# A cross-attention and ternary-FFN kernel with its first phase rebuilt: split input load, a bank for each turn and Q, weight sums ahead of slot 0

### What is the reference?

```python
def attention(q, k, v, mask):
    Q, K, V = proj(q, wq, bq), proj(k, wk, bk), proj(v, wv, bv)
    scores = einsum('bhqd,bhkd->bhqk', Q, K) / sqrt(32)
    scores = where(mask == 0, 1e-09, scores)
    return merge_heads(einsum('bhqk,bhkd->bhqd', softmax(scores), V)) @ wo + bo

def weight_quant(w):                       # one scale for the whole matrix
    scale = 1.0 / clip(mean(abs(w)), 1e-05)
    return clip(round(w * scale), -1.0, 1.0) / scale

def bitlinear(x, w, b):
    return act_quant(rmsnorm(x)) @ weight_quant(w).T + b

x = x + attention(layernorm(x), ctx, ctx, mask)
x = x + bitlinear(gelu(bitlinear(layernorm(x), w1, b1)), w2, b2)
```

### What does the change do?

The first batch comes in by four transfers, each with a semaphore of its own, and its layer-norm factors are worked out for two tiles at a time; VectorE applies them to all four tiles. Each of the first turns has a bank of its own, and so has each of the first batch's four Qs; K goes to `ps_t`. `wq` is loaded ahead of `wk`, and the key projection stands between the second and the third part of the first Q. The absolute sums of all four pieces of w1, their total and the scale come ahead of slot 0. GpSimd rounds pieces 0, 2, 3, 5, 7, 4 (one at a time, piece 0 ahead of slot 0), VectorE pieces 1 and 6; before, each engine rounded four. The turns of the pieces stand in slots 2 to 5 and 9, 10, 12, 13, and loads, sums, the split of `wo` and batch 1's turns and key projection move to fitting slots.

```diff
--- before.py
+++ after.py
@@ -59,8 +59,8 @@
     for b in range(1, NB):
         base = U * (b - 1)
         if b == 1:
-            turns = {3: ("c", 0), 5: ("x", 0), 6: ("x", 1), 7: ("x", 2), 8: ("k", 0), 9: ("x", 3)}
-            proj = {5: ("k", 0), 6: ("v", 0), 10: ("q", 0), 12: ("q", 1), 13: ("q", 2), 14: ("q", 3)}
+            turns = {2: ("c", 0), 4: ("x", 0), 5: ("x", 1), 6: ("x", 2), 7: ("x", 3), 8: ("k", 0)}
+            proj = {3: ("k", 0), 6: ("v", 0), 8: ("q", 0), 10: ("q", 1), 12: ("q", 2), 14: ("q", 3)}
             stats, norm = (1, 2), (3, 3)
         else:
...
-    TURN = (0, 1, 2, 3, 6, 5, 7, 4)
-    ROUND_AT = (2, 2, 3, 3, 8, 8, 9, 9)
-    TURN_AT = (3, 4, 5, 6, 9, 10, 11, 12)
-    SUM_ACT_AT = {0: 2, 2: 4, 5: 6}
-    SUM_DVE_AT = {0: 3, 4: 5, 6: 7}
-    TOTAL_AT = {1: 0, 7: 1}
-    SCALES_AT = {2: 0, 8: 1}
-
-
-
-
-    YT = [("c", 0, 0), ("x", 0, 0), ("x", 0, 1), ("k", 0, 0), ("x", 0, 2), ("x", 0, 3)]
+    TURN = (0, 1, 2, 3, 5, 6, 7, 4)
+    TURN_AT = (2, 3, 4, 5, 9, 10, 12, 13)
+    ROUND_DVE_AT = {0: 1, 8: 6}
+    ROUND_POOL_AT = {1: (2,), 3: (3,), 7: (5,), 9: (7,), 11: (4,)}
+    ROUND_DVE = (1, 6)
+    ROUND_POOL = (0, 2, 3, 5, 7, 4)
+    SUM_ACT = (0, 2, 4, 6)
+    SUM_ACT_AT = {2: 4, 4: 6}
+    SUM_DVE_AT = {4: 7, 6: 5}
+    TOTAL_AT = 7
+    SCALES_AT = 7
+    YT = [("c", 0, 0), ("x", 0, 0), ("x", 0, 1), ("x", 0, 2), ("x", 0, 3), ("k", 0, 0)]
     FIRST = len(YT)
     AJ = [("k", 0, 0)] + [("q", 0, g) for g in range(G)]
-    Y = YT[1::2]
+    Y = [("x", 0, 0), ("k", 0, 0)]
     for n in range(NU):
         k = tile_at(n, ATT0)
         if k is not None:
...
         def turn_bank(use):
-            return ps_t if YT_N[use] < FIRST and YT_N[use] % 2 == 0 else ps_y
+            i = YT_N[use]
+            return (ps_t, ps_y, ps_z, ps_s[1], ps_s[2], ps_y)[i] if i < FIRST else ps_y
+        def q_bank(a, g):
+            return (ps_a, ps_s[3], ps_s[1], ps_s[2])[g] if a == 0 else ps_a
+        def k_bank(a):
+            return ps_t if a == 0 else ps_a
+        def ready(p):
+            if p in ROUND_DVE:
+                return "w_ready_dve", ROUND_DVE.index(p) + 1
+            return "w_ready_pool", ROUND_POOL.index(p) + 1
@@ -290,14 +308,14 @@
             def slot(n):
                 if n == 2:
+                    sp.wait_ge(s["wT_full"], 4)
+                    load_piece(6)
+                if n == 3:
+                    sp.wait_ge(s["wT_full"], 8)
+                    load_piece(7)
+                if n == 4:
                     sp.wait_ge(s["wo_split"], 1)
                     load_piece(5)
-                if n == 4:
-                    sp.wait_ge(s["wT_full"], 4)
-                    load_piece(6)
-                if n == 5:
-                    sp.wait_ge(s["wT_full"], 8)
-                    load_piece(7)
                 k = tile_at(n, YOUT0)
                 if k is not None:
@@ -323,20 +341,20 @@
                     wait(sp, "hidden_ready", b)
                     sp.dma_start(ctx_s, ctx_in[b]).then_inc(s["ctx_in"], 16)
-            sp.dma_start(xn[:], x_v[0]).then_inc(s["x_in"], 16)
+            for t in range(T):
+                sp.dma_start(xn[:, t], xt_v[0, t]).then_inc(s[f"first{t}_in"], 16)
             sp.dma_start(ctx_s, ctx_in[0]).then_inc(s["ctx_in"], 16)
-            sp.dma_start(wk_s[:], wk.rearrange("(k p) n -> p k n", p=P)).then_inc(s["wk_in"], 16)
             sp.dma_start(stage.rearrange("p (k n) -> p k n", k=KD), wq.rearrange("(k p) n -> p k n", p=P)
                          ).then_inc(s["wq_in"], 16)
+            sp.dma_start(wk_s[:], wk.rearrange("(k p) n -> p k n", p=P)).then_inc(s["wk_in"], 16)
             sp.dma_start(mask0_in, mask_v[0]).then_inc(s["mask_in"], 16)
-            for p in range(3):
+            for p in range(4):
                 load_piece(p)
             sp.dma_start(wv_s[:], wv.rearrange("(k p) n -> p k n", p=P)).then_inc(s["wv_in"], 16)
-            load_piece(3)
+            wait(sp, "turn_full", YT_N[("x", 0, 3)] + 1)
+            sp.dma_start(xn[:], x_v[1]).then_inc(s["x_in"], 16)
             wait(sp, "turn_full", YT_N[("k", 0, 0)] + 1)
             sp.dma_start(ctx_s, ctx_in[1]).then_inc(s["ctx_in"], 16)
-            wait(sp, "turn_full", YT_N[("x", 0, 3)] + 1)
-            sp.dma_start(xn[:], x_v[1]).then_inc(s["x_in"], 16)
             sp.wait_ge(s["wq_split"], 1)
             sp.dma_start(stage.rearrange("p (k n) -> p k n", k=KD), wo.rearrange("(k p) n -> p k n", p=P)
...
             def project_ctx(a, what, w):
-                bank = a_bank((what, a, 0))
...
                 if n == 0:
-                    wait_free(YT[FIRST - 2])
+                    wait(pe, "a_evac", AJ_ACT[("k", 0, 0)] + 1)
                 wait(pe, "p_evac", n)
                 wait(pe, "prob_ready", n + 1)
@@ -526,15 +541,13 @@
             def total_weights(m):
                 pe.wait_ge(s["abs_act"], 2 * (m + 1))
                 pe.wait_ge(s["abs_dve"], 2 * (m + 1))
+                wait(pe, "xT_low", 2)
                 wait(pe, "wT_act", 8 * m)
                 nc.tensor.matmul(ps_z[:, 0:4], ones, w_abs[:, m], start=True, stop=True).then_inc(s["w_sum"], 1)
             def turn_piece(j, quarters):
...
                     attend(k)
-                if n in TOTAL_AT:
-                    total_weights(TOTAL_AT[n])
+                if n == TOTAL_AT:
+                    total_weights(1)
...
+                for k in range(KD):
+                    last = nc.tensor.matmul(ps_a[:], w[:, k, 0:P], m[:, k], start=(i == 0 and k == 0),
+                                            stop=(i == 2 and k == KD - 1))
+                return last
             pe.wait_ge(s["consts_pool"], 2)
             keep_busy(40)
             turn_ctx(0)
             keep_busy(12)
+            for k in range(KD):
+                turn_xn(0, k)
+            pe.wait_ge(s["wq_high"], 1)
+            wait(pe, "turn_evac", YT_ACT[("x", 0, 3)] + 1)
+            first_q(wq_h, xnT_h, 0)
+            pe.wait_ge(s["xT_low"], KD)
+            first_q(wq_h, xnT_l, 1)
             pe.wait_ge(s["wk_in"], 16)
             project_ctx(0, "k", wk_s)
-            turn_xn(0, 0)
-            turn_xn(0, 1)
+            pe.wait_ge(s["wq_split"], 1)
+            first_q(wq_l, xnT_h, 2).then_inc(s["a_full"], 1)
             turn_keys(0)
-            turn_xn(0, 2)
-            turn_xn(0, 3)
-            first_q()
             for g in range(1, G):
                 project_q(0, g)
+            total_weights(0)
             for n in range(NU):
                 slot(n)
...
-                                            ps_a[:, 0:whole * P].rearrange("p (t q) -> p t q", q=P),
+                                            q_bank(a, g)[:, 0:whole * P].rearrange("p (t q) -> p t q", q=P),
...
                     evac_piece(TURN_AT.index(n), 0)
-                if n == 1:
+                if n == 3:
...
-            evac_keys(0)
             for k in range(KD):
                 evac_turn(("x", 0, k))
+            sum_abs(0)
+            evac_keys(0)
             act.wait_ge(s["bias_ready"], 1)
-            for g in range(G):
-                evac_q(0, g)
-            sum_abs(0)
+            evac_q(0, 0)
+            evac_q(0, 1)
+            sum_abs(2)
+            evac_q(0, 2)
+            evac_q(0, 3)
             for n in range(NU):
                 slot(n)
...
             def ln1_stats(a, t):
-                wait(dve, "x_in", 16 * (a + 1))
+                if a == 0:
+                    dve.wait_ge(s[f"first{t}_in"], 16)
+                else:
...
                     softmax_max(n)
-                for j in range(0, 8, 2):
-                    if n == ROUND_AT[j]:
-                        round_piece(j)
-                if n == 1:
+                if n in ROUND_DVE_AT:
+                    round_piece(ROUND_DVE_AT[n])
...
             v.memset(masked_c[:], MASKED_SCORE).then_inc(s["consts_dve"], 1)
             for t in range(T):
                 ln1_stats(0, t)
+            for half in range(2):
+                dve.wait_ge(s["ln1_math"], 3 * half + 3)
+                for t in (2 * half, 2 * half + 1):
+                    v.tensor_scalar(xn[:, t], xn[:, t], ln1[:, 2, t:t + 1], ln1[:, 1, t:t + 1], ALU.add, ALU.mult
+                                    ).then_inc(s["xn_ready"], 1)
             dve.wait_ge(s["bias_col_in"], 32)
             v.tensor_scalar(bq_col[:], bq_col[:], SCALE, None, ALU.mult).then_inc(s["bias_ready"], 1)
-            for t in (2, 3):
-                dve.wait_ge(s["ln1_math"], 3)
-                v.tensor_scalar(xn[:, t], xn[:, t], ln1[:, 2, t:t + 1], ln1[:, 1, t:t + 1], ALU.add, ALU.mult
-                                ).then_inc(s["xn_ready"], 1)
-            xT_low(0, 0)
-            xT_low(0, 1)
-            add_bk(0)
-            xT_low(0, 2)
-            xT_low(0, 3)
+            for k in range(KD):
+                xT_low(0, k)
             dve.wait_ge(s["wq_high"], 1)
```

(68 more changed lines are left out.)

### What did one profiled run look like?

One profiled execution on the slowest core, in us unless ns is written; L12 is line 12 of the kernel. 1 busy time (PEld: TensorE's weight loads), 2 busy tenths in 40 slices (PEclk: granted clock), 3 DMA queues, 4 the chain that ended last, 5 costly groups with the idle time before them and its releaser, 6 DMA issues.

```text
span 739.8 us, 13877 instructions
## 1 busy us (share of the span) xinstructions
PE 662.3 (90%) x4856; PEld 428.5 (58%) x4856; DVE 603.0 (82%) x1060; ACT 522.6 (71%) x1455; POOL 506.1 (68%) x645
## 2 busy tenths in 40 slices
PE   8755778989999999999999999999999998888885
PEld 6524566755666567656666666656665664554532
DVE  3397586689979898899888988989798888888783
ACT  2264536686888877886788678868888778887360
POOL 3036363766877787777977687768777668877764
PEclk9977979999999999999999999999999999999997
DMA  9943003034122433343334322351222333333244
GB/s 304 379 151 129 1 15 106 17 55 109 44 63 66 122 78 79 66 122 78 79 65 99 100 65 64 64 116 48 67 65 65 79 65 65 65 65 66 57 79 113
DMA packets 109204, 65.37 MB, mean 88 GB/s; under 512 B 90775, under 2 KB 90775, under 8 KB 108495
## 3 DMA queue, kind: packets, MB, share of 16 engines
q1 hardware_dynamic: 108079, 64.49, 34.9%
q10 hardware_dynamic: 1056, 0.00, 0.1%
HBM read 35.12 MB, written 8.39 MB: 59 GB/s over the span
## 4 chain that ended last, share of the span: by engine, by line
PE 39%; DVE 30%; ACT 11%; issue 7%; POOL 5%; DMA 5%; SPq 3%; DVEq 0%; POOLq 0%; ACTq 0%
PE ps_a L405 13%; PE ps_z L507 6%; PE ps_y L522 5%; PE ps_a L435 4%; DVE hs L880 4%; DVE yw L857 3%; DMA q_xT<-q_x 3%; DVE hid L873 3%; PE ps_a L478 3%; ACT prob L693 3%; PE ps_t L466 2%; POOL hid L1121 2%; POOL q_h L1128 2%; DVE yq L860 2%; DVE bn L817 2%
## 5 line engine op out<-in xcount | busy, mean ns | idle before, releaser
L1114 POOL TENSOR_TENSOR prob<-prob,pinv 128x480 f32<-128x480 f32 x128 | 126.5, 988 | 166.5 <-DVE pinv L839 166.4
L693 ACT ACTIVATE prob<-ps_s,nmax 128x120 f32<-128x120 f32 x512 | 180.5, 384 | 25.2 <-DVE nmax L834 24.9
L507 PE MATMUL ps_z<-w1T,q_xT 128*128 128x512 bf16 x476 | 123.1, 381 | 5.6 <-DMA q_xT<-q_x 5.5
L693 ACT ACTIVATION_READ_ACCUMULATOR prob<-ps_s,nmax 128x1 f32 x512 | 117.4, 229 | 0.0
L522 PE MATMUL ps_y<-w2T,q_hT 128*128 128x512 bf16 x480 | 113.2, 379 | 0.3 <-DMA q_hT<-xn 0.3
L873 DVE SCALAR_TENSOR_TENSOR hid<-ps_z,y_deq,b_row 128x512 f32<-128x512 f32 x119 | 88.6, 745 | 25.2 <-PE ps_z L507 25.1
L831 DVE COPY_PREDICATED_SCALAR ps_s<-hidden_key,masked_c 128x480 f32 x128 | 89.6, 700 | 18.0 <-PE ps_s L456 18.0
L466 PE MATMUL ps_t<-ident,prob 128*120 128x128 f32 x512 | 79.0, 277 | 12.8 <-ACT probT L665 10.2
L834 DVE TENSOR_REDUCE nmax<-ps_s 128x4 f32<-128x480 f32 x128 | 84.2, 658 | 4.4
L665 ACT COPY probT<-ps_t 120x512 f32<-120x512 f32 x128 | 79.5, 621 | 8.7 <-PE ps_t L466 8.6
L522 PEld LDWEIGHTS ps_y<-w2T,q_hT 128*128 128x128 bf16 x480 | 45.9, 98 | 61.1 <-issue 10.4
(11 more groups left out here) (155 smaller groups left out, 1400.8 us busy)
## 6 DMA issues: line engine op xcount, KB each, us to landing
xn<-in_x_dram SPq DMA_DIRECT2D x8, 1024.0 KB, 5.8
x<-in_x_dram SPq DMA_DIRECT2D x32, 256.0 KB, 2.7
out_dram<-x SPq DMA_DIRECT2D x32, 256.0 KB, 3.4
hid<-in_L_ffn_w_dram SPq DMA_DIRECT2D x4, 1024.0 KB, 8.9
w2T<-in_L_ffn_w_dram SPq DMA_DIRECT2D x2, 1024.0 KB, 14.0
ctx_k<-in_ctx_dram SPq DMA_DIRECT2D x8, 240.0 KB, 3.7
ctx_k<-in_mask_Bx1xSxS_ik_dram SPq DMA_DIRECT2D x7, 240.0 KB, 2.9
wk_s<-in_L_xattn_wk_dram SPq DMA_DIRECT2D x1, 1024.0 KB, 8.8
```

The lines of the kernel that those rows point to most:

```text
L507: last = nc.tensor.matmul(bank[:], q_xT[:, k % 3, i], w1T[:, i, c * CH:(c + 1) * CH], start=(i == 0), stop=(i == KD - 1))
L693: last = nc.scalar.activation(prob[:, n % 3, g * S2:(g + 1) * S2], ps_s[n % HG][:, g * S2:(g + 1) * S2], ACT.Exp, bias=nmax[:, n % 4, g:g ...
L1114: gp.tensor_tensor(pr, pr, pinv[:, n % 4].unsqueeze(2).to_broadcast([P, HG, S2]), ALU.mult).then_inc(s["prob_ready"], 1)
```

### What were the times without the change?

| what | value |
|---|---|
| median of 3 executions | 743.72 us (740.01 to 750.9) |
| the profiled execution | 741.57 us |
| its span in the trace | 739.8 us |
| mean granted TensorE clock | 0.97 of full speed |
| busy, TensorE / VectorE / ScalarE / GpSimd | 662.3 / 603.0 / 522.6 / 506.1 us |

### What was predicted before the run?

The stretch ahead of slot 14 was taken to be bound by the chain to the first scores (4 us) and w1's scale (some 10 us), counted whole 13 us: 743.7 - 13 = 730.7, say 730.5 us, range 720 to 740.

### Did it help?

New time over old: 0.965, so faster.

| | before | after |
|---|---|---|
| median | 747.21 us (4 executions, 740.01 to 750.9, the three of the table above among them) | 719.2 us (4 executions, 718.17 to 724.32) |
| profiled execution | 741.57 us | 718.17 us |
| its span | 739.8 us | 716.4 us |
| mean granted TensorE clock | 0.97 | 0.986 |

The ratio is 0.965, with a 95% interval of 0.9553 to 0.9747: faster, by 3.5%. Two of the four executions of the kernel before took over 750 us and lift its median. Timed later, beside the experiments, the same kernel took 741.3 us (median of 12) and 741.4 (median of 7); against these the 719.2 us are a gain of 3.0%, nearer to the 23.4 us by which the two traces differ. The changed kernel was not timed again beside the experiments.

The account below looks back on a forecast made before the run.

Parts of the forecast that it names:

- within 2%: Whole kernel: the case that its time changes by no more than 2% either way, chance 0.53.
- The start: Chain to the first scores: turns about 3 us earlier, three Q waits (2.3 us) gone; scores 4 us earlier, near 32.
- The key projection: In the start: moved between the parts of the first Q, it gives part of the gain back; no size given.
- w1: its scale at 32 us forecast: Ahead of slot 14: scale near 32 instead of 48.21, pieces 0, 2, 3 ready near 52 instead of 61 or later; some 10 us.
- the slots that follow should keep most of that lead, not add to it: Slots after w1's pieces: VectorE rounds two pieces fewer (about 8 us) but its maxima and evictions still bind; 13 us at slot 14.
- The rival: GpSimd's roundings delay the probabilities, two pieces costing TensorE 5.9 us each, early lead lost: 756 us; slower by over 2%: 0.05.

### Why the prediction came out as it did

The change was forecast to bring 13 us (743.7 to 730.5), and it brought 23.4 us in the traces, and in the medians 3.5% beside the first timing of the kernel before (719.2 us, ratio 0.965) and 3.0% beside the later ones. The direction was right, the forecast size was little more than half of what came, and "within 2%" had been held the likeliest case. The lead, below, is by how much earlier the scores of a slot begin than in the kernel before.

**The main cause of what was measured.** Ahead of the FFN, TensorE was held up again and again by operands and banks that were not ready, and the change shortens this phase in three stages, each with its own share. TensorE's listed waits fell from 20.5 to 15.9 us between slots 0 and 8, and from 9.9 to 5.0 us between slots 8 and 16. The new start alone, put into the kernel before, took 737.84 us against 741.3 for the kernel before on the same chip. With the new schedule of w1 as well, 729.15 us. With the new schedule of the second matrix and of batch 1 too, which is the whole change, 719.2 us (timed apart from the other three). The last stage is the largest: between the scores of slot 8 and slot 24 it adds 11.1 us of lead, and with that stage alone put back the lead stays at 12.1 to 12.4 us over the same slots.

**The start: 4 us forecast, 5.2 us seen at the first scores.** The statistics overlapping the four landings, and the Qs without their wait for ScalarE, worked as reasoned: TensorE's first turns moved from 14.17 to 11.63 us (2.5 us, forecast 3) and the first scores from 36.0 to 30.75. The key projection, which was to give part of that back, gave nothing back: the second Q begins 3.1 us earlier, at 21.24 instead of 24.37. Alone, the start gave 4.7 us at the first scores and a median lower by 3.5 us.

**w1: its scale at 32 us forecast, 30.0 seen; its third GpSimd piece ready near 52 us forecast, 50.2 seen; a lead of 12.4 us at slot 8.** Right, if with one price for unequal cases inside: GpSimd's piece was put at 5.9 us from the kernel before. That was the price with VectorE rounding at the same time. Its first piece now takes 3.9 us alone (passes of 1.97 and 1.89 us), its second 5.6 us, since VectorE rounds beside it again, and its third 3.9 us.

**The step that failed: "the slots that follow should keep most of that lead, not add to it."** At slot 14 the lead was forecast to be 13 us, and the first FFN product, in that slot, came 22.0 us earlier. The step was argued from VectorE's load: freed of two pieces it would still be tied to maxima and evictions. The runs showed some 11 us more between slots 8 and 24. The stretch from the scores of slot 8 to those of slot 16 went from 50.1 to 40.4 us, about half of it idle time of TensorE (8.7 to 3.7 us) and half busy time (41.4 to 36.7 us). Before, TensorE waited there 2.2 us for a piece rounded by VectorE, 1.8 us for an eviction of VectorE behind a rounding, and 1.5 us for Qs to leave their bank. The granted clock was 0.53 of full speed from 90 to 100 us, near the lower of the two levels (1.2 of 2.4 GHz), and the 32 matmuls of the scores took 2.08 us instead of 1.17; after the change it was 1.0 in the whole stretch. The clock was already low when the longest wait began, at 95 us, and no run separates the two.

Either part of this stage alone leaves half of its gain or more out: with only the rounding put back the kernel took 727.4 us, with only the places put back 726.4, against 729.15 with both put back and 719.2 with neither. In the traces, the rounding as changed is worth 4.6 us of lead between slots 8 and 24 and the places 6.1, which adds up to the whole; in the medians one part alone is worth 2.7 and 1.8 us and both 10.0, so an even split is not settled. Moving a single piece back to VectorE cost 0.9 us of lead, and four turns in a row instead of two and two cost nothing (719.65 us). So VectorE's load is not what binds these slots; which work stood where is. With a Q in slot 8, TensorE's wait for the key eviction behind it is 0.3 us instead of 1.8, and without the two engines rounding at once in slot 9 its wait for an eviction goes from 2.4 us to 0.3. That the second scale comes a slot earlier may have its part; it was not tested alone. The trace of the kernel before had shown where to look, 27.8 us between slots 8 and 12 against 18.8 between slots 16 and 20, and the forecast did not price that.

**The rival, that GpSimd's six roundings hold the probabilities back (756 us), did not occur.** GpSimd is free for them: in the changed kernel no wait of TensorE for a normalization is listed between slots 0 and 16, and one of 1.2 us appears only with the places put back.

**Why two engines rounding at once pay twice.** In the kernel before, VectorE's second pass over a piece took 2.89 us beside GpSimd's 2.74; alone they take 1.23 and 1.89:

```profile
48.84 1.29 DVE L928 TENSOR_SCALAR hid<-hid,w_inv 128x2048 f32<-128x2048 f32 x1
50.16 2.89 DVE L931 TENSOR_SCALAR hid<-hid 128x2048 f32<-128x2048 f32 x1
```

The times fit a turn by turn use: VectorE's first pass 48.84 to 50.13, GpSimd's first then ends at 51.97, VectorE's second at 53.05, GpSimd's second at 54.80, each 1.1 to 1.8 us behind the one before it, which is about its own undisturbed duration. The same holds in the changed kernel, where both round in slot 0: GpSimd's pass ends at 34.69, VectorE's at 35.77, GpSimd's at 37.61, VectorE's at 38.69, GpSimd's at 40.43. The Trainium skill, "SBUF — State Buffer", in the section "SBUF: two separate sides", calls the port pair that VectorE (in a 2-port mode, or with two inputs in SBUF against a GpSimd operation that reads SBUF) and GpSimd share "an **exclusive lock**, not a bandwidth split": the first to start keeps it for its whole instruction. The trace agrees, with the ends above.

### What carries over to other kernels?

Price each stage of a phase against the pace of the steady state, from marks that recur in the timeline: the stage that ran 9 us over the pace of later slots (27.8 against 18.8 us) is where a new schedule paid, though VectorE looked full there. Compare over a stretch that holds the same work in both kernels, as work that moves across a mark looks like a gain. Give TensorE its long independent products in front of a wait for a freshly made operand. Stagger long elementwise passes of VectorE and GpSimd, and never take the duration of a pass from a stretch where the other engine ran one too.

### What was not expected of the hardware?

The new start depends on which of two engines comes first. In the execution with four turns in a row, VectorE was applying the layer norm to two tiles when `wq` landed and GpSimd began to copy it (timeline):

```profile
10.90 2.70 DVE L1023 TENSOR_SCALAR xn<-xn,ln 128x512 f32<-128x512 f32 x2 [0.87 <-POOL ln L1086]
11.44 1.89 POOL L1215 CAST wq_h<-x 128x2048 fp32r<-128x2048 f32 x1 [0.57 <-DMA x<-in_L_xattn_wq_dram]
...
13.66 1.11 PE L427 MATMUL ps_y<-ident,xn 128*128 128x128 f32 x4 [2.88 <-DVE xn L1023]
```

The two tiles took 2.70 us instead of 1.00; the times fit GpSimd's copy having come between them; the turns began at 13.66 instead of 11.63, TensorE had waited 2.88 us and its turns took 1.11 us instead of 0.66, and the first scores came at 34.22 instead of 30.75 us. In the changed kernel's profiled execution the two tiles ran from 10.57 to 11.57 and the copy began at 11.49, when the second tile was well under way: a shift of a few tenths of a microsecond between the two engines went with first scores 3.5 us later. Not all of that is the copy's. In the run with only the rounding put back the copy also came between the tiles (it began at 10.94 us, and they took 2.63 us), but the turns, at 13.17, took 0.66 us, and the first scores came at 32.29: 1.5 us late. Where they came 3.5 us late, the granted clock from 14 to 21 us was 0.78, against 1.0 in these two other executions.
